# ScalarE takes over the second step's rows of ten of the 32 pairs, in an attention and mixture-of-experts kernel on one core

## The chip, the cores and the metric

One Trainium2 chip, one core of it. The metric is device time in microseconds, the median of several executions. The engines are called by the names of the profile: PE (TensorE matmul), PEld (its weight load), DVE (VectorE), ACT (ScalarE), POOL (GpSimd), SP (SyncE, which only starts DMAs here).

## The reference

Two layers in a row, both on 1024 rows (2 batches of 512) of 256 numbers. The first is attention with a causal mask and a GEGLU, and matters here only as what comes before. The second is a mixture of experts:

```python
logits = flat @ router_w.T
scores = jnp.sqrt(jax.nn.softplus(logits))
_, idx = jax.lax.top_k(scores + expert_bias, K)          # K = 4 of E = 32 experts
topv = jnp.take_along_axis(scores, idx, axis=1); topv = topv / (topv.sum(...) + 1e-20)
def _clamped_swiglu(x, wg, wu, wd):
    g = jnp.clip(x @ wg.T, -7.0, 7.0)
    u = jnp.clip(x @ wu.T, -7.0, 7.0)
    return jax.nn.silu(g) * u @ wd.T
out = sum over experts of probs * _clamped_swiglu(flat, ...) + _clamped_swiglu(flat, shared ...)
x = _layernorm(x + out)
```

`wg` and `wu` are 128x256, `wd` is 256x128, all f32. The result must have about f32's accuracy.

## The kernel before

Each matmul against weights is done in three passes on f16: every f32 number is split in a high part and a low part, and high x high, high x low and low x high are summed (`three`, L515). The experts' weights lie in `w_hi` and `w_lo`, split beforehand.

The 4096 (row, expert) choices are sorted by expert. An expert's rows are worked in steps of W = 128, a last step of an expert may run over into the next one's rows, and there are 64 steps at most, which makes 32 pairs. Four units of two tiles for the shared expert come ahead of them, so unit u = pair + 4 (SHARED = 4). Which expert a step has, and at which row it begins, is known only on the chip: these numbers are loaded into registers, and every address that depends on one is worked out in the engine's sequencer just ahead of the instruction (`bass.ds(...)`; FUSED_REGOPS and ALU_OP in the trace).

The work is a pipeline over slots s = 0 to 39. In each slot every engine does its part of several units, in an order that is written out by hand. An engine works strictly in this order. For slots 7 to 15, to which most of the change belongs, it is:

- POOL (L469 to L477): indirect DMAs fetch the rows in sorted order, two tiles of 128 rows for each b, ahead of everything.
- PE (L784 to L805): `gate_up_mm(s)` (12 matmuls of 256 columns: two steps, two halves of the contraction, three passes), `turn_rows(s - 1)` (four transposes of fetched rows), `turn_h(s - 1)` (two transposes), `down_mm(s - 2)` (12 matmuls of 128 columns).
- DVE (L1216 to L1247): `clip(s)` (L1148), `low_rows(s - 2)` (L1116, the low half of the transposed rows), `low_h_of(s - 1)` (L1159), `gate_times_up(s)` (L1154), `stage(s + 2)` (L1139). In slot 6 the order is another one: `low_rows(3)`, `low_rows(4)`, `stage` of pairs 3 and 4, and only then `clip(6)`; behind `gate_times_up(6)` comes `shared_rows(3)` (L1168), which `down_mm(5)` in slot 7 waits for (L701).
- ACT (L1523 to L1539): `high_rows(s - 2)` (L1482), `high_h_of(s - 1)` (L1493, waits for `turn_h`), `silu(s)` (L1487, waits for `clip`), and `put(s - 3, 0)`, `put(s - 3, 1)` (L1498, which bring the result of `down_mm` from PSUM to its place in `yd`). `low_rows` waits for `high_rows` of the same b, `high_rows` for `turn_rows`.

`stage(u)` copies the rows of a pair out of `xd`, where all transposed rows lie in order (four parts: two chunks, high and low), to the buffer `xw[u % 2]`, whose address is fixed. The first step goes to columns 0 to 127 of each part, the second to 128 to 255: two copies of 128x512 f16. It waits for `xt_ready` (the rows are all there, by `low_rows`) and for `gu_done` (the matmuls that read this buffer before are done). `gate_up_mm(u)` reads `xw[u % 2]` and waits for `staged` (L677) and for `clipped`.

Pairs 0 to 3 are staged in slot pair + 3, all others (from LATE = 4) in slot pair + 2; pairs 4 to 13 thus in slots 6 to 15, and their gate/up matmuls are in slots 8 to 17. `turn_rows` ends with slot 16.

`down_mm(s - 2)` in slot s waits for `y_put` (L699): both puts of slot s - 1 must be done, since they empty the bank that it writes.

Of the kernel before, what the change touches and what calls it, by code (L numbers as in the profile page):

```python
# [12 lines left out]
ACT = mybir.ActivationFunctionType  # L13
# [14 lines left out]
W = P  # L28
# [3 lines left out]
SHARED = T // 2  # L32
# [35 lines left out]
def attn_moe_program(nc, x, consts, small, rbias, expand, project, router, experts, out):  # L68
# [4 lines left out]
    with ExitStack() as ctx:  # L73
# [3 lines left out]
        def sem(name):  # L77
            return ctx.enter_context(nc.semaphore(name))
# [36 lines left out]
        def w_slot(e):  # L115
# [77 lines left out]
        xd = front[:, 0:2 * WIDE].bitcast(F16).rearrange("p (a n) -> p a n", a=2 * DC)  # L193
        yd = middle[:, 0:2 * WIDE].rearrange("p (c n) -> p c n", c=DC)
        xw = [oh[:, :, :, :].rearrange("p t k e -> p (t k e)").rearrange("p (a n) -> p a n", a=2 * DC),
              logit_work[:, 4 * D:6 * D].bitcast(F16).rearrange("p (a n) -> p a n", a=2 * DC)]
# [96 lines left out]
        xth_ready = sem("xth_ready")  # L293
        xt_ready = sem("xt_ready")
        staged = sem("staged")
        gu_done = sem("gu_done")
        clipped = sem("clipped")
        silu_ready = sem("silu_ready")
# [53 lines left out]
        LATE = 4  # L352

        def twos_needed(pair):

            return min(TWOS, ceil((pair + 1) * 2 * W / (2 * P))) if pair >= 0 else 0
# [12 lines left out]
        def turned_in(slot):  # L369

            pairs = [p for p in range(PAIRS) if slot == (p + 1 if p >= LATE else p + 2)]
            return [b for p in pairs for b in range(twos_needed(p - 1), twos_needed(p))]

        def staged_in(slot):

            return [p for p in range(PAIRS) if slot == (p + 2 if p >= LATE else p + 3)]

        def turned_back_in(slot):

            pair = slot - 4 - SHARED  # L380
            return range(twos_final(pair - 1), twos_final(pair)) if 0 <= pair < PAIRS else range(0)
# [6 lines left out]
        def hh_of(u):  # L388

            return rings[:, (16 + (u - 2) * 2) * P:(18 + (u - 2) * 2) * P] if 2 <= u < SHARED else hh[:, u % 2, :]  # L390
        LAST_SLOT = UNITS + 4

        MOST = 20

        def halves_of(u):

            if u < SHARED:
                return [gu[:, u % 2, half * 2 * P:(half + 1) * 2 * P].rearrange("p (i n) -> p i n", i=2) for half in range(2)]
            steps = gu[:, u % 2, :].rearrange("p (i h n) -> p i h n", i=2, h=2)
            return [steps[:, :, half, :] for half in range(2)]  # L400
# [104 lines left out]
        def _(pe):  # L505
# [9 lines left out]
            def three(dst, lefts, rights, chunks_ready=None):  # L515


                n = len(lefts)
                for c in range(n):
                    if chunks_ready is not None:  # L520
                        pe.wait_ge(hlo_ready, chunks_ready + c)
                    for a_, b_ in ((0, 0), (0, 1), (1, 0)):
                        mm = pe.matmul(dst, lefts[c][a_], rights[c][b_], start=(c == 0 and a_ + b_ == 0),  # L523
                                       stop=(c == n - 1 and a_ == 1))
                return mm
# [122 lines left out]
            def weights_of(expert, at, n):  # L648

                cols = slice(expert * WE + at, expert * WE + at + n) if isinstance(expert, int) else bass.ds(expert + at, n)  # L650
                return [w[:, cols] for w in (w_hi, w_lo)]
# [23 lines left out]
            def gate_up_mm(u, experts):  # L675

                pe.wait_ge(staged, u - SHARED + 1)  # L677
                pe.wait_ge(clipped, u - 1)
                for i, expert in enumerate(experts):
                    rows = slice(i * W, (i + 1) * W)  # L680
                    mm = three(bank[GU[u % 2]][:, i * 2 * P:(i + 1) * 2 * P],
                               [[xw[u % 2][:, part * DC + c, rows] for part in range(2)] for c in range(DC)],
                               [weights_of(expert, c * 2 * P, 2 * P) for c in range(DC)])
                mm.then_inc(gu_done, 1)
# [98 lines left out]

            for s in range(LAST_SLOT):  # L784
                pair = s - SHARED
# [38 lines left out]
        def _(dve):  # L824
# [296 lines left out]
            def load_first_rows(pair, n):  # L1121
                _, values = nc.values_load_multi_w_load_instructions(
                    r_row[0:1, 2 * pair:2 * (pair + n)], engines=[mybir.EngineType.DVE], min_val=0, max_val=ROWS,
                    skip_runtime_bounds_check_because="the rows were bounded where they were counted")
                for i in range(2 * n):
                    first_rows[2 * pair + i] = values[i]

            def stage(u):

                pair = u - SHARED  # L1130
                if pair == 0:
                    dve.wait_ge(pad_ready, 1)
                if pair == MOST:
                    load_first_rows(MOST, PAIRS - MOST)
                dve.wait_ge(xt_ready, twos_needed(pair))
                if u >= SHARED + 2:
                    dve.wait_ge(gu_done, u - 1)
                for i in range(2):
                    ins = dve.tensor_copy(xw[u % 2][:, :, i * W:(i + 1) * W], xd[:, :, bass.ds(first_rows[2 * pair + i], W)])  # L1139
                ins.then_inc(staged, 1)  # L1140

# [73 lines left out]

            for s in range(LAST_SLOT):  # L1216
                early = s <= LATE + 2
# [16 lines left out]
                if not early:  # L1234
                    for pair in staged_in(s):
                        stage(SHARED + pair)
# [70 lines left out]
        def _(act):  # L1307
# [172 lines left out]
            def high_rows(b):  # L1480
                act.wait_ge(xt_done, b + 1)
                act.activation(xd[:, 0:DC, 2 * b * P:2 * (b + 1) * P], bank[XT[b % 2]][:, :].rearrange("p (c n) -> p c n", c=DC),  # L1482
                               ACT.Copy).then_inc(xth_ready, 1)

            def silu(u):
                act.wait_ge(clipped, u + 1)
                act.activation(sg[:, u % 2, :].rearrange("p (i n) -> p i n", i=2), halves_of(u)[0],  # L1487
                               ACT.Silu, scale=1.0 if u < SHARED else 1.0 / UP).then_inc(silu_ready, 1)

            def high_h_of(u):  # L1490
                act.wait_ge(dn_done, max(u - 2, SHARED))
                act.wait_ge(hturned, u - SHARED + 1)
                act.activation(hTs[:, u % 3, 0, :], bank[HT[u % 2]][:, 0:2 * P], ACT.Copy).then_inc(hth_ready, 1)  # L1493

            def put(u, i, row):
                act.wait_ge(dn_done, u + 1)
                act.wait_ge(y_put, 2 * (u - SHARED) + i)
                act.activation(yd[:, :, bass.ds(row, W)],  # L1498
                               bank[DN[u % 2]][:, i * DC * W:(i + 1) * DC * W].rearrange("p (c n) -> p c n", c=DC),
                               ACT.Copy, scale=1.0 / (UP * UP)).then_inc(y_put, 1)  # L1500

            def take_back(b):
                act.wait_ge(yt_done, b + 1)
                if b >= 4:
                    for i in range(2):
                        act.wait_ge(homed[(2 * b + i) % AHEAD], 16 * (b // 4))
                act.activation(ring_twos[b % 4], bank[YT[1]][:, :].rearrange("p (i d) -> p i d", d=D), ACT.Copy).then_inc(y_odd, 1)

            rows_of = {}

            def step_values(pair, n):
                _, rows = nc.values_load_multi_w_load_instructions(
                    r_row[0:1, 2 * pair:2 * (pair + n)], engines=[mybir.EngineType.Activation], min_val=0, max_val=ROWS,
                    skip_runtime_bounds_check_because="the rows were bounded where they were counted")
                for i in range(n):
                    rows_of[pair + i] = rows[2 * i:2 * i + 2]

            for u in range(SHARED):
                silu(u)
            act.wait_ge(te_loaded, 2)  # L1520
            step_values(0, MOST - 4)
            step_values(MOST - 4, 4)
            for s in range(LAST_SLOT):  # L1523
                done = s - 3 - SHARED
                if done == MOST:
                    step_values(MOST, PAIRS - MOST)
                for b in turned_in(s - 1):
                    high_rows(b)
                if SHARED < s <= UNITS:
                    high_h_of(s - 1)  # L1530
                if SHARED <= s < UNITS:
                    silu(s)
                if 0 <= done < PAIRS:
                    put(s - 3, 0, rows_of[done][0])
                for b in turned_back_in(s):
                    if b % 2:
                        take_back(b)
                if 0 <= done < PAIRS:
                    put(s - 3, 1, rows_of[done][1])  # L1539
# [96 lines left out]
```

## Time and profile before

| | us |
|---|---|
| median of 3 runs | 247.15 (246.21 to 248.19) |
| the profiled execution | 246.04 |
| its span, first to last instruction | 244.2 |
| PE busy in the span | 195.9 (80%) |
| DVE busy | 186.5 (76%) |
| ACT busy | 139.8 (57%) |
| POOL busy | 70.3 (29%) |

The span is what the rows' times count from; the execution takes 1.8 us more than its span. The slots of the mixture of experts run from about 112 to 207 us. The page's chain that ended last gives PE 43% of the span, DVE 24%, ACT 12%; TensorE's granted clock is full in nearly all of the slots.

### The profile page before, as it was taken

To read this page: it belongs to the slowest core of one execution; us is meant where nothing else is said; L and a number is where in the kernel's file an instruction comes from. 1 tells how busy PE (TensorE), PEld (TensorE's weight loads), DVE (VectorE), ACT (ScalarE), POOL (GpSimd) and SP (SyncE) were. 2 spreads that over 40 slices of the span, in tenths; PEclk is the share of its full clock that TensorE was granted. 3 is DMA by queue.
4 is the path that set the end of the run, shared out by engine and by line. 5 is a ranking of instruction groups with operands and counts; after the bars stand their busy time and mean duration, and the time that the engine had idled before them with its cause. 6 is when DMAs were issued, how large, how long until landed. Compare 5 with 4: busy or idle time off the path is not lost.

```text
span 244.2 us, 5093 instructions
## 1 busy us (share of the span) xinstructions
PE 195.9 (80%) x1504; PEld 154.0 (63%) x1504; DVE 186.5 (76%) x506; ACT 139.8 (57%) x337; POOL 70.3 (29%) x77
## 2 busy tenths in 40 slices
PE   0399987698998597984789999999799998662950
PEld 0235433577996385763678999888788896541630
DVE  2889988889998869987688989976878775300894
ACT  2779996956886432331146776754465556602573
POOL 0000000050000000047777786000665766650000
PEclk9999999799999769599999999999999999987696
DMA  6895679433468200003333331000131222128933
GB/s 178 332 389 169 224 219 311 131 118 120 141 190 269 89 16 0 0 24 100 102 105 105 110 109 46 1 4 3 64 111 56 97 96 103 67 107 270 349 111 129
DMA packets 17016, 31.54 MB, mean 129 GB/s; under 512 B 2528, under 2 KB 10080, under 8 KB 16992
## 3 DMA queue, kind: packets, MB, share of 16 engines
q1 hardware_dynamic: 13920, 22.84, 28.5%
q0 software_dynamic: 3072, 8.39, 10.8%
q8 instruction: 14, 0.23, 0.4%
q14 instruction: 10, 0.08, 0.1%
HBM read 24.93 MB, written 6.29 MB: 128 GB/s over the span
## 4 chain that ended last, share of the span: by engine, by line
PE 43%; DVE 24%; ACT 12%; issue 7%; DMA 6%; POOL 6%; POOLq 0%; ACTq 0%; DVEq 0%; SPq 0%
PE bank L523 25%; DVE w_lo L848 5%; ACT w_hi L1331 3%; DVE front L1266 3%; PE bank L693 3%; PE bank L658 3%; PE bank L593 3%; POOL choice_rows L500 2%; PE bank L644 2%; POOL logit_work L475 2%; PE bank L634 2%; DMA w_hi<-choice_rows 2%; POOL cst L475 2%; PE bank L579 1%; DMA front<-in_x 1%
## 5 line engine op out<-in xcount | busy, mean ns | idle before, releaser
L1148 DVE TENSOR_SCALAR rings<-bank 128x512 f32<-128x512 f32 x36 | 24.7, 688 | 8.5 <-PE bank L523 8.1
L1493 ACT ACTIVATE rings<-bank 128x256 f16<-128x256 f32 x32 | 12.3, 383 | 31.3 <-PE bank L693 31.3
L1498 ACT ACTIVATE middle<-bank 128x256 f32 x64 | 24.4, 381 | 4.8 <-ACT middle L1498 4.7
L523 PE MATMUL bank<-rings,w_hi 128*128 128x128 f16 x256 | 26.1, 220 | 0.1
L523 PE MATMUL bank<-w_hi,oh 128*128 x128 | 23.7, 273 | 2.4 <-DVE rings L1148 1.6
L500 POOL DMA_INDIRECT choice_rows<-logit_work,home x16 | 16.0, 997 | 29.6 <-DVE logit_work L1176 25.9
L523 PE MATMUL bank<-rings,w_lo 128*128 128x128 f16 x128 | 23.8, 219 | 0.0
L523 PE MATMUL bank<-w_hi,logit_work 128*128 x128 | 23.6, 273 | 0.0
L475 POOL DMA_INDIRECT logit_work<-x_rows,token x16 | 16.2, 1010 | 24.8 <-DVE token L1104 20.2
L848 DVE SCALAR_TENSOR_TENSOR w_lo<-front,w_hi 128x768 f16<-128x768 f32 x24 | 22.2, 947 | 0.7 <-ACT w_hi L1331 0.6
L523 PEld LDWEIGHTS bank<-rings,w_hi 128*128 x256 | 20.0, 98 | 2.0 <-issue 0.9
L1331 ACT ACTIVATE w_hi<-front 128x768 f16<-128x768 f32 x24 | 19.7, 834 | 2.0 <-DMA front<-in_experts 1.9
L1487 ACT ACTIVATE rings<-rings 128x256 f32<-128x256 f32 x36 | 14.9, 413 | 9.0 <-DVE rings L1148 8.5
L1159 DVE TENSOR_TENSOR rings<-bank,rings 128x256 f16<-128x256 f32 x32 | 13.5, 420 | 6.8 <-ACT rings L1493 6.7
L820 PE MATMUL bank<-front,cst 128*128 128x256 f32 x32 | 10.7, 488 | 9.1 <-ACT front L1547 8.9
L523 PE MATMUL bank<-w_hi 128*128 128x512 f16 (+1 forms) x36 | 14.9, 414 | 3.3 <-DVE w_lo L863 2.1
L462 POOL COPY middle<-sc 128x4096 f16<-128x4096 f16 x1 | 3.6, 3593 | 48.5 <-DVE rings L942 48.5
L523 PE MATMUL bank<-w_lo,logit_work 128*128 x64 | 17.4, 273 | 0.0
L523 PE MATMUL bank<-w_lo,oh 128*128 x64 | 17.4, 272 | 0.0
L500 POOL DMA_INDIRECT choice_rows<-cst,home x16 | 15.8, 986 | 5.7 <-issue 4.3
L475 POOL DMA_INDIRECT cst<-x_rows,token x16 | 15.4, 964 | 4.9 <-issue 3.3
L1154 DVE TENSOR_TENSOR rings<-rings 128x256 f32<-128x256 f32 x36 | 15.1, 418 | 1.3 <-ACT rings L1487 0.9
(194 smaller groups left out, 511.0 us busy)
## 6 DMA issues: line engine op xcount, KB each, us to landing
front<-in_experts SPq DMA_DIRECT2D x24, 384.0 KB, 3.5
w_hi<-choice_rows SPq DMA_DIRECT2D x8, 512.0 KB, 7.6
logit_work<-in_experts SPq DMA_DIRECT2D x8, 384.0 KB, 3.9
front<-in_x SPq DMA_DIRECT2D x2, 512.0 KB, 4.6
x_rows<-z_sb SPq DMA_DIRECT2D x8, 128.0 KB, 2.8
out<-front SPq DMA_DIRECT2D x8, 128.0 KB, 1.7
cst<-in_consts SPq DMA_DIRECT2D x1, 740.5 KB, 7.6
middle<-in_expand SPq DMA_DIRECT2D x1, 576.0 KB, 4.9
```

The lines of the kernel that those rows point to most:

```text
L475: pool.indirect_dma_start(ring_twos[j // 2 % 4][:, j % 2, :], None, x1_dram.ap(), bass.IndirectOffsetOnAxis(ap=token[:, j:j + 1], axis=0)) ...
L500: pool.indirect_dma_start(y_dram.ap(), bass.IndirectOffsetOnAxis(ap=home[:, j:j + 1], axis=0), ring_twos[j // 2 % 4][:, j % 2, :], None).t ...
L523: mm = pe.matmul(dst, lefts[c][a_], rights[c][b_], start=(c == 0 and a_ + b_ == 0), stop=(c == n - 1 and a_ == 1))
L820: mm = pe.matmul(bank[t][:, 0:D], ident, weighted[:, t % 4, k, :], start=False, stop=(k == 1))
L848: dve.scalar_tensor_tensor(out=w_lo[:, cols], in0=w_slot(e), scalar=UP, in1=w_hi[:, cols], op0=ALU.mult, op1=ALU.subtract).then_inc(wlo_re ...
L1148: dve.tensor_scalar(gu[:, u % 2, :], source[:, :], most, -most, ALU.min, ALU.max).then_inc(clipped, 1)
L1154: dve.tensor_tensor(hh_of(u).rearrange("p (i n) -> p i n", i=2), sg[:, u % 2, :].rearrange("p (i n) -> p i n", i=2), halves_of(u)[1], ALU. ...
L1159: dve.tensor_tensor(hTs[:, u % 3, 1, :], bank[HT[u % 2]][:, 0:2 * P], hTs[:, u % 3, 0, :], ALU.subtract).then_inc(ht_ready, 1)
L1331: act.activation(w_hi[:, e * WE:(e + 1) * WE], w_slot(e), ACT.Copy, scale=UP).then_inc(whi_ready, 1)
L1487: act.activation(sg[:, u % 2, :].rearrange("p (i n) -> p i n", i=2), halves_of(u)[0], ACT.Silu, scale=1.0 if u < SHARED else 1.0 / UP).the ...
L1493: act.activation(hTs[:, u % 3, 0, :], bank[HT[u % 2]][:, 0:2 * P], ACT.Copy).then_inc(hth_ready, 1)
L1498: act.activation(yd[:, :, bass.ds(row, W)], bank[DN[u % 2]][:, i * DC * W:(i + 1) * DC * W].rearrange("p (c n) -> p c n", c=DC), ACT.Copy, ...
```

## The change

The copy of the second step's rows goes from DVE to ACT for pairs 4 to 13, with a semaphore of its own. On ACT it stands behind `silu` and ahead of the first `put` of its slot. The rest of the pairs are staged by DVE as before.

```diff
+        staged_by_act = sem("staged_by_act")
...
+        SHARED_STAGING = range(LATE, 14)
...
             def gate_up_mm(u, experts):
                 pe.wait_ge(staged, u - SHARED + 1)
+                if u - SHARED in SHARED_STAGING:
+                    pe.wait_ge(staged_by_act, SHARED_STAGING.index(u - SHARED) + 1)
                 pe.wait_ge(clipped, u - 1)
...
                 if u >= SHARED + 2:
                     dve.wait_ge(gu_done, u - 1)
-                for i in range(2):
+                for i in range(1 if pair in SHARED_STAGING else 2):
                     ins = dve.tensor_copy(xw[u % 2][:, :, i * W:(i + 1) * W], xd[:, :, bass.ds(first_rows[2 * pair + i], W)])
                 ins.then_inc(staged, 1)
...
+            def stage_second(pair):
+                u = pair + SHARED
+                act.wait_ge(xt_ready, twos_needed(pair))
+                act.wait_ge(gu_done, u - 1)
+                act.activation(xw[u % 2][:, :, W:2 * W], xd[:, :, bass.ds(rows_of[pair][1], W)],
+                               ACT.Copy).then_inc(staged_by_act, 1)
...
                 if SHARED <= s < UNITS:
                     silu(s)
+                for pair in staged_in(s):
+                    if pair in SHARED_STAGING:
+                        stage_second(pair)
                 if 0 <= done < PAIRS:
                     put(s - 3, 0, rows_of[done][0])
```

`rows_of`, the registers with the first rows, is loaded on ACT already, for the puts.

## Rows read from the trace of the kernel before

**Rows 1.** Windows: us; busy us (count) of PE, PEld, DVE, ACT, POOL; PEclk, DMA share, GB/s.
```profile
125.16:152.96 27.80, 27.75 (x314) 25.67 (x312) 25.05 (x64) 18.27 (x50) 20.22 (x25) 1.00 0.32 92
```

**Rows 2.** Chain of work that ended last, in order of time: start us, us, what.
```profile
127.89 0.22 PE bank L693 x2
...
128.16 2.57 PE bank L523 x24
...
136.65 1.98 PE bank L523 x24
...
154.66 0.71 PE bank L523 x12
...
155.44 1.48 PE bank L523 x12
```

**Rows 3.** Timeline of DVE: start us, us, engine, line, operation [idle before, releaser].
```profile
125.31 0.49 DVE L1139 COPY oh<-front 128x512 f16 x2
125.72 0.69 DVE L1148 TENSOR_SCALAR rings<-bank 128x512 f32<-128x512 f32 x1
...
127.23 0.68 DVE L1168 SCALAR_TENSOR_TENSOR z_sb<-bank,z_sb 128x512 f32<-128x512 f32 x1
...
136.03 0.69 DVE L1148 TENSOR_SCALAR rings<-bank 128x512 f32<-128x512 f32 x1 [0.22 <-PE bank L523]
136.64 0.68 DVE L1116 TENSOR_TENSOR front<-bank,front 128x512 f16<-128x512 f32 x1
...
137.90 0.49 DVE L1139 COPY oh<-front 128x512 f16 x2
```

**Rows 4.** Timeline of ACT, same columns.
```profile
126.44 0.42 ACT L1487 ACTIVATE rings<-rings 128x256 f32<-128x256 f32 x1 [0.63 <-DVE rings L1148]
...
136.75 0.38 ACT L1493 ACTIVATE rings<-bank 128x256 f16<-128x256 f32 x1 [0.63 <-PE bank L693]
137.03 0.41 ACT L1487 ACTIVATE rings<-rings 128x256 f32<-128x256 f32 x1
137.33 0.38 ACT L1498 ACTIVATE middle<-bank 128x256 f32 x1
137.88 0.39 ACT L1498 ACTIVATE middle<-bank 128x256 f32 x1 [0.17 <-ACT middle L1498]
138.16 0.59 ACT L1482 ACTIVATE front<-bank 128x512 f16<-128x512 f32 x1
...
153.69 0.38 ACT L1498 ACTIVATE middle<-bank 128x256 f32 x1 [0.17 <-ACT middle L1498]
```

**Rows 5.** Timeline of PE: the first gate/up matmul of slots 8, 10, 12, 17.
```profile
129.25 0.28 PE L523 MATMUL bank<-w_hi,oh 128*128 x1
...
134.52 0.27 PE L523 MATMUL bank<-w_hi,oh 128*128 x1
...
139.79 0.27 PE L523 MATMUL bank<-w_hi,oh 128*128 x1
...
152.97 0.27 PE L523 MATMUL bank<-w_hi,logit_work 128*128 x1
```

**Rows 6.** Waits in PE's sequencer (PEldq) by source line: two in slot 8, one in slot 10.
```profile
L689 PEldq EVENT_SEMAPHORE  x1: 51/51/51, 130.3 to 130.3; - x1
...
L699 PEldq EVENT_SEMAPHORE  x1: 51/51/51, 130.4 to 130.4; - x1
...
L699 PEldq EVENT_SEMAPHORE  x1: 51/51/51, 138.3 to 138.3; - x1
```

**Rows 7.** Groups of ACT instructions by line and shape, whole span.
```profile
L1493 ACT ACTIVATE rings<-bank 128x256 f16<-128x256 f32 x32 | 12.3, 383 | 31.3 <-PE bank L693 31.3
L1482 ACT ACTIVATE front<-bank 128x512 f16<-128x512 f32 x16 | 9.3, 591 | 4.2 <-PE bank L634 4.2
...
L1345 ACT ACTIVATE w_hi<-middle 128x512 f16<-128x512 f32 x4 | 2.5, 630 | 0.1
...
L1469 ACT ACTIVATE middle<-sc 128x1024 f16<-128x1024 f16 x1 | 1.0, 1039 | 0.0
```

## The prediction

> **What bounds the kernel now.** I first looked at the windows over the stretch in which pairs 4 to 13 are staged and multiplied. PE is busy 27.75 of 27.80 us there at full granted clock, DVE 25.05, ACT only 18.27 [rows 1]. The chain of waits says the same: from 128.16 on it is almost wholly PE's, and two slots take 5.27 us (134.52 to 139.79), 2.64 each: 1.98 of gate/up and down matmuls, 0.22 for `turn_h`, the rest for `turn_rows` [rows 2, 5]. So work taken off DVE is not itself on the path. DVE in slot 10 waits 0.22 us for PE before its clip (136.03), and its two copies (0.49 us, so 0.20 from the first to the second) end 138.39, while pair 8 is needed on PE only at 139.79 [rows 3, 5].
>
> The timeline of ACT shows where ACT's part is tight. In slot 10 it waits 0.63 us for PE's `turn_h`, then does `high_h_of` (136.75), `silu` (137.03), the two `put`s (137.33, 137.88) and `high_rows` (138.16) [rows 4]. The second put ends 138.26, and PE's sequencer passes L699, the wait of `down_mm` for it, at 138.3: 0.04 behind the put, so it had been standing there. The first gate/up matmul after that `down_mm` starts at 139.79 [rows 5, 6]. So PE is full, but its sequencer, which reads the waits and works out the experts' addresses, is released by the put only shortly ahead.
>
> How much shortly? Two places in the trace show PE without that lead. In slot 7 `down_mm` is released by `shared_rows` (L1168, end 127.91) and the next gate/up starts at 129.25, 1.34 later [rows 3, 5]. In slots 16 and 17 the put of 153.69 ends 154.07 and gate/up of slot 18 starts 155.44, 1.37 later, although PE's own work from 152.97 would be done at 152.97 + 1.98 + 0.22 = 155.17 [rows 2, 4, 5]. In slot 10 the distance is 139.79 - 138.26 = 1.53. Hence a put has 1.53 - 1.34 = 0.19 us to spare before PE loses time.
>
> **The change part by part.**
>
> *DVE, one copy and its address less in ten slots.* 0.20 us each. In slots 7 to 15 it is worth nothing: DVE waits for PE's matmuls before its clip anyway and would wait 0.2 longer. In slot 6 it is worth something: there the copies of pair 4 stand ahead of the clip (125.31, then 125.72), ACT's silu waited 0.63 for that clip, and L1168, which releases `down_mm` of slot 7, comes behind it [rows 3, 4]. Those 24 matmuls took 2.57 instead of 1.98 [rows 2]. L1168 ends 0.20 earlier, at 127.71.
>
> *PE, one wait more ahead of ten gate/ups.* Two waits that follow each other in slot 8 start at 130.3 and 130.4, and each lasts 0.051 [rows 6]. So the ends are 0.05 and, since those starts are rounded, 0.15; I take 0.10. While the sequencer leads it is hidden; without the lead it counts. For slot 8: 127.71 + 1.34 + 0.10 = 129.15, against 129.25: 0.10 gained. The copies themselves are ready more than 1 us before PE asks, so this wait holds nothing up for its value.
>
> *ACT, one copy more ahead of the first put.* No row shows this copy. Its nearest row is L1345, 128x512 from SBUF into f16, 0.630; an ACT instruction gives way to the next about 0.10 before it ends (136.75 + 0.38 against 137.03), so 0.53. Ends: 0.28 (L1493, half the elements, 0.383) and 0.94 (L1469, twice the elements, f16 on both sides, 1.039); L1482, the same size from PSUM, lies between at 0.49 [rows 4, 7]. I take 0.53. The copy also waits for `low_rows` of its own slot, which in slot 10 runs 136.64 to 137.32, and its address comes after that wait: 0.13 (ends 0.05, and 0.17, the gap between the puts at 137.71 and 137.88). So it starts 137.45 instead of the put at 137.33. Both puts, and `high_rows` behind them, come 0.12 + 0.53 = 0.65 late. ACT's idle 0.63 + 0.17 per slot is no cover, since most of it lies ahead of `high_h_of`, before the work that the copy depends on.
>
> *What PE makes of it.* Let G(s) be the start of gate/up in slot s. `low_rows` starts G + 2.12 (136.64 - 134.52). Then: its 0.68, the gap 0.13, the copy 0.53, put to put 0.55, the second put 0.38, release to gate/up 1.34 + 0.10. Sum: G(s+2) cannot be before G(s) + 5.83, where it is 5.27 now. The loop closes over two slots, so each two slots cost 0.56.
> Even slots: G(8) = 129.15, G(10) = 134.98 (now 134.52), G(12) = 140.81, G(14) = 146.64, G(16) = 152.47 (now 134.52 + 3 x 5.27 = 150.33): 2.14 late. Odd slots: `low_rows` of slot 9 waits a little for the late `high_rows` (133.45 + 0.59 + 0.05 = 134.09), so G(11) = 134.09 + 0.68 + 0.13 + 0.53 + 0.55 + 0.38 + 1.44 = 137.80, and G(17) = 137.80 + 3 x 5.83 = 155.29, now 152.97: 2.32 late. Slot 16 has no copy on ACT, so G(18) comes from PE and its sequencer: 155.29 + 2.35 = 157.64, against 155.44: 2.2 late. From there the program is as before and every later step hangs on PE's progress, so I carry the 2.2 to the end.
>
> The profiled execution took 246.04 us, of which the span is 244.2; after it I expect a span of 246.4 and 248.2 in all. The median of the runs, 247.15, lies 1.1 above; with 2.2 added it is 249.35.
> The bounds: the copy enters four times on the even chain. At 0.28 it gives 2.2 - 4 x 0.25 = +1.2, at 0.94 +3.8.
>
> **The rivals.**
>
> *B, the late put is hidden.* The sequencer is further ahead than I read, PE has queued work enough, and nothing moves. For it: PE shows no idle in slots 9 to 16. Against it: 155.44, where PE was late by 0.27 behind a put. The time: 247.15, at best 0.1 less.
> The Trainium skill ("TensorE: Matmul & The Clock Gate", the section on the array's architectural detail) gives TensorE's queue a depth of 64 instructions, with weight loads pulled ahead. By that rule the queue would hold most of a slot (30 matmuls and 30 weight loads) and a put 0.65 late would not be seen, which is this rival; the late gate/up at 155.44 [rows 2] disagrees.
>
> *C, not slower.* The stall of slot 7 (2.57 against 1.98) shrinks by the 0.20 that DVE gives, or goes with 0.6, and nothing comes against it. It needs a put less than 0.19 - 0.10 = 0.09 late, so a copy that fits between silu and put; from there on B and C decide, above it A does. 246.5 to 246.95.
>
> *D, ACT and DVE become the bound.* A round `high_rows`, `low_rows`, copy, two puts, `high_rows` takes 0.59 + 0.05 + 0.68 + 0.13 + 0.53 + 0.55 + 0.28 = 2.81 per slot, just under the 2.92 of the loop above. With a copy of 0.94 it is 3.22, and eight slots cost 8 x (3.22 - 2.64) = 4.6: 251.8. For it: no row has this strided f16 source with a register's address. Against it: L1345 and L1469 lie on one line of time over elements, and 512 elements sit on its 0.63.
>
> That the change does not do what it says I leave at nothing: the copy and wait are plain in the diff.
>
> **How the numbers follow.** A (my forecast, own range 248.35 to 250.95): 0.64. B: 0.14. C: 0.06. D: 0.16. The range goes from B's 246.9 to 251.3, inside D; outside are C's lower part and some two thirds of D. One per cent, 2.5 us, is about what a measurement of this kernel can tell from no change. A at +2.2 lies just under it: four tenths of A are over, which is 0.26, and D 0.16: slower 0.42. Same: 0.38 of A, 0.14 of B and 0.03 of C, 0.55. Faster by over 1% leaves 0.03, for a gain that I can't price.
>
> **What would show it.** Right: first gate/up matmuls of slots 8 to 17 5.83 us apart by twos; the second put ending some 4.4 after G instead of 3.74; a new ACT group of ten, near 0.63 each; L1139 54 times, not 64; PE with idle marked "issue" before down or gate/up in slots 9 to 16; L1168 of slot 6 at 127.0; from slot 18 on the old distances. Wrong: PE still 2.64 a slot with late puts (then B); a copy of 0.9 or a `low_rows` that waits for `high_rows` in every slot (D); puts hardly later (C).

## The result, and the profile after

| | before | changed |
|---|---|---|
| median, us | 246.21 (11 runs, 245.53 to 248.19) | 247.48 (11 runs, 247.03 to 248.57) |
| span of the profiled execution, us | 244.2 | 245.8 |

The ratio is 1.0045, with a 95% interval of 1.0025 to 1.0064: 1.1 us slower (0.6 to 1.6). The forecast was 2.2 us slower. The direction, the place and the mechanism are as forecast; the size is half, and 1.1 lies just under the forecast's own bounds of +1.2 to +3.8. In these runs the kernel before has a median of 246.21, where the three that the forecast started from had 247.15.

The windows of slots 8 to 17, before and changed (from the first gate/up matmul of slot 8 to that of slot 17: us, busy us and count of PE, PEld, DVE, ACT, POOL, granted clock, DMA share, GB/s):

```profile
129.25:152.97 23.72, 23.72 (x271) 22.46 (x271) 21.12 (x54) 15.97 (x44) 17.14 (x22) 1.00 0.31 91
```

```profile
128.88:154.55 25.67, 25.67 (x271) 22.67 (x271) 19.53 (x46) 22.08 (x55) 16.18 (x22) 1.00 0.28 81
```

The kernel before does these nine slots in 152.97 - 129.25 = 23.72 us [rows 5], the changed one in 25.67, at the same granted clock. ACT is busy for 86% of them now, and for 67% before. Note that PE's busy time still equals the window: its matmuls only start further apart, and each is counted to its modelled end. The bare busy share would say that nothing waits here, and the idle marked "issue" that the forecast named as a sign does not appear. What tells is the distance between first matmuls. Timeline of PE, the first gate/up matmuls of slots 7, 10, 11, 12, 16, 17, 18:

```profile
125.62 0.28 PE L526 MATMUL bank<-w_hi,logit_work 128*128 x1
...
134.56 0.28 PE L526 MATMUL bank<-w_hi,oh 128*128 x1
...
137.37 0.28 PE L526 MATMUL bank<-w_hi,logit_work 128*128 x1
...
140.30 0.28 PE L526 MATMUL bank<-w_hi,oh 128*128 x1
...
151.72 0.28 PE L526 MATMUL bank<-w_hi,oh 128*128 x1
...
154.55 0.28 PE L526 MATMUL bank<-w_hi,logit_work 128*128 x1
...
156.88 0.28 PE L526 MATMUL bank<-w_hi,oh 128*128 x1
```

In the kernel before, the matmul of slot 7 starts at 125.97:

```profile
125.97 0.28 PE L523 MATMUL bank<-w_hi,logit_work 128*128 x1
```

134.56 to 140.30 is 5.74 for two slots, and so it goes on to 151.72 (2 x 5.71); before it was 5.27 [rows 5]. In the chain of waits (start us, us, what) the time is in the gate/up and down matmuls themselves, alternately 2.31 and 2.11 instead of 1.98, while the transposes between them keep their 0.44 and 0.22:

```profile
133.78 2.31 PE bank L526 x24
136.09 0.44 PE bank L637 x4
136.52 0.22 PE bank L698 x2
136.74 2.11 PE bank L526 x24
```

Timeline of ACT, from the second put of slot 9 to `high_rows` of slot 11 (L1505 is `high_h_of`, L1499 `silu`, L1494 the new copy, L1510 the puts, L1487 `high_rows`; compare [rows 4]):

```profile
135.66 0.38 ACT L1510 ACTIVATE middle<-bank 128x256 f32 x1 [0.17 <-ACT middle L1510]
...
136.84 0.38 ACT L1505 ACTIVATE rings<-bank 128x256 f16<-128x256 f32 x1 [0.31 <-PE bank L698]
137.12 0.41 ACT L1499 ACTIVATE rings<-rings 128x256 f32<-128x256 f32 x1
137.53 0.63 ACT L1494 ACTIVATE oh<-front 128x512 f16 x1
138.06 0.37 ACT L1510 ACTIVATE middle<-bank 128x256 f32 x1
138.60 0.39 ACT L1510 ACTIVATE middle<-bank 128x256 f32 x1 [0.17 <-ACT middle L1510]
138.88 0.59 ACT L1487 ACTIVATE front<-bank 128x512 f16<-128x512 f32 x1
```

In the kernel before the second put starts 137.88 - 134.52 = 3.36 after its slot's first gate/up matmul [rows 4, 5], here 138.60 - 134.56 = 4.04, and it ends 4.43 after it, where some 4.4 was forecast. And the second put of slot 9 ends 135.66 + 0.38 = 136.04, and gate/up of slot 11 starts 137.37, 1.33 later: PE has no lead left. The ten copies are the groups (by line and shape) of

```profile
L1494 ACT ACTIVATE logit_work<-front 128x512 f16 x5 | 3.2, 630 | 0.4 <-DVE front L1121 0.3
L1494 ACT ACTIVATE oh<-front 128x512 f16 x5 | 3.1, 627 | 0.0
```

so 0.63 each, and the put follows 0.53 behind the copy's start (138.06 - 137.53). Both are the forecast's figures.

DVE, slot 6 and slot 10 (L1144 copies, L1153 clip, L1173 `shared_rows`, L1121 `low_rows`; compare [rows 3]):

```profile
124.53 0.49 DVE L1144 COPY logit_work<-front 128x512 f16 x2
124.93 0.52 DVE L1144 COPY oh<-front 128x512 f16 x1
125.37 0.67 DVE L1153 TENSOR_SCALAR rings<-bank 128x512 f32<-128x512 f32 x1
...
126.87 0.69 DVE L1173 SCALAR_TENSOR_TENSOR z_sb<-bank,z_sb 128x512 f32<-128x512 f32 x1
...
136.12 0.69 DVE L1153 TENSOR_SCALAR rings<-bank 128x512 f32<-128x512 f32 x1 [0.74 <-PE bank L526]
136.73 0.68 DVE L1121 TENSOR_TENSOR front<-bank,front 128x512 f16<-128x512 f32 x1
...
137.99 0.28 DVE L1144 COPY oh<-front 128x512 f16 x1
```

In slot 10 `low_rows` starts as before 0.61 behind the clip, and only one copy follows (137.99). In slot 6 three copies are there instead of four, but the third took 0.52 instead of 0.29: the clip comes 0.44 behind its start, where a step from copy to copy is 0.20. What was saved is spent. More of this below.

### The profile page after: what moved, and what is told of

Its sections match the earlier page's. It is cut to its first block, busy times and chain, and to the rows that moved or that the text cites. A ratio compares the mean times of both kernels' runs of the same rounds, so it can differ in the third digit from the quotient of the medians.

```text
span 245.8 us, 5103 instructions
## 1 busy us (share of the span) xinstructions
PE 195.8 (80%) x1504; PEld 153.3 (62%) x1504; DVE 184.4 (75%) x496; ACT 146.0 (59%) x347; POOL 69.6 (28%) x77
## 4 chain that ended last, share of the span: by engine, by line
PE 47%; DVE 24%; ACT 12%; issue 7%; DMA 5%; POOL 2%; DVEq 0%; POOLq 0%; ACTq 0%; SPq 0%
PE bank L526 26%; DVE w_lo L853 4%; PE bank L825 4%; ACT w_hi L1336 3%; PE bank L596 3%; PE bank L637 3%; PE bank L698 3%; PE bank L647 2%; POOL choice_rows L503 2%; PE bank L674 2%; DMA w_hi<-choice_rows 2%; PE bank L582 1%; DMA front<-in_x 1%; DMA front<-in_experts 1%; DVE front L1271 1%
## 5 line engine op out<-in xcount | busy, mean ns | idle before, releaser
L1153 DVE TENSOR_SCALAR rings<-bank 128x512 f32<-128x512 f32 x36 | 24.7, 688 | 11.6 <-PE bank L526 11.3
L1505 ACT ACTIVATE rings<-bank 128x256 f16<-128x256 f32 x32 | 12.3, 384 | 26.2 <-PE bank L698 25.7
L1510 ACT ACTIVATE middle<-bank 128x256 f32 x64 | 24.3, 380 | 4.5 <-ACT middle L1510 4.5
L478 POOL DMA_INDIRECT logit_work<-x_rows,token x16 | 15.5, 966 | 24.6 <-DVE token L1109 20.1
L1499 ACT ACTIVATE rings<-rings 128x256 f32<-128x256 f32 x36 | 14.8, 412 | 10.3 <-DVE rings L1153 9.9
L825 PE MATMUL bank<-front,cst 128*128 128x256 f32 x32 | 11.2, 513 | 9.2 <-ACT front L1562 9.2
L526 PE MATMUL bank<-w_hi 128*128 128x512 f16 (+1 forms) x36 | 14.4, 399 | 4.6 <-DVE w_lo L868 2.2
L526 PEld LDWEIGHTS bank<-w_hi,oh 128*128 128x128 f16 x128 | 12.4, 97 | 6.5 <-issue 4.8
```

Source lines behind the costliest of these rows:

```text
L478: pool.indirect_dma_start(ring_twos[j // 2 % 4][:, j % 2, :], None, x1_dram.ap(), bass.IndirectOffsetOnAxis(ap=token[:, j:j + 1], axis=0)) ...
L825: mm = pe.matmul(bank[t][:, 0:D], ident, weighted[:, t % 4, k, :], start=False, stop=(k == 1))
L1153: dve.tensor_scalar(gu[:, u % 2, :], source[:, :], most, -most, ALU.min, ALU.max).then_inc(clipped, 1)
L1510: act.activation(yd[:, :, bass.ds(row, W)], bank[DN[u % 2]][:, i * DC * W:(i + 1) * DC * W].rearrange("p (c n) -> p c n", c=DC), ACT.Copy, ...
```

## The experiments

Theory P is the forecast's: ACT's copy makes both puts late, PE's sequencer waits for the second put with almost no time to spare, and every two slots close this loop once. The rivals are that ACT's load or PE's new wait costs as such (H), and that the loss belongs to one end of the range. All ratios are to the kernel before, run beside each other; its median was 246.2 to 246.6 throughout. "Slots 8 to 17" is the time between the first gate/up matmuls of these two slots in one profiled execution of each kernel: 23.72 before, 25.67 changed.

| kernel | median | ratio (95%) | slots 8 to 17 |
|---|---|---|---|
| changed | 247.48 | 1.0045 (1.0025 to 1.0064) | 25.67 |
| e1, copy behind the puts | 245.91 | 0.9983 (0.9962 to 1.0003) | 23.72 |
| e2, copy on ACT only | 247.99 | 1.0062 (1.0041 to 1.0084) | 25.84 |
| e3, two waits more | 248.68 | 1.0097 (1.0070 to 1.0123) | 26.31 |
| e4, half of the pairs | 247.26 | 1.0036 (1.0021 to 1.0052) | 24.69 |
| e6, no second copy | 246.64 | 0.9994 (0.9978 to 1.0010) | 23.72 |
| e7, changed, one put first | 243.93 | 0.9894 (0.9873 to 0.9914) | 23.72 |
| e8, before, one put first | 243.73 | 0.9903 (0.9876 to 0.9929) | 23.72 |
| e9, copy ahead | 246.35 | 0.9989 (0.9973 to 1.0006) | 23.72 |
| e10, copy of 256 on ACT only | 247.26 | 1.0029 (1.0005 to 1.0053) | 24.97 |
| e11, copy of 128 on ACT only | 247.15 | 1.0030 (1.0004 to 1.0055) | 24.54 |
| e12, before, both puts first | 243.43 | 0.9871 (0.9829 to 0.9913) | 23.72 |
| e13, changed, both puts first | 243.39 | 0.9861 (0.9820 to 0.9902) | 23.72 |

**e1: the same copy, behind the puts.**

```diff
-                for pair in staged_in(s):
-                    if pair in SHARED_STAGING:
-                        stage_second(pair)
                 if 0 <= done < PAIRS:
                     put(s - 3, 0, rows_of[done][0])
...
                 if 0 <= done < PAIRS:
                     put(s - 3, 1, rows_of[done][1])
+                for pair in staged_in(s):
+                    if pair in SHARED_STAGING:
+                        stage_second(pair)
```

> The changed kernel with one move: ACT's copy stands behind the second put of its slot instead of ahead of the first. Theory P (the copy costs because it makes the two puts 0.65 us late, and PE's sequencer waits for them): the second put ends 3.7 after the slot's first gate/up matmul as in the kernel before, two slots take 5.27 us again, and the whole is within 0.3 us of the kernel before (246.2). Rival H (the hand-over itself costs: ACT's added load or PE's wait for ACT): 1.0 to 1.3 us above the kernel before, as the changed kernel is, and two slots take 5.7.

Timeline of ACT in slot 10 of e1:

```profile
136.60 0.38 ACT L1505 ACTIVATE rings<-bank 128x256 f16<-128x256 f32 x1
136.88 0.41 ACT L1499 ACTIVATE rings<-rings 128x256 f32<-128x256 f32 x1
137.19 0.38 ACT L1510 ACTIVATE middle<-bank 128x256 f32 x1
137.73 0.38 ACT L1510 ACTIVATE middle<-bank 128x256 f32 x1 [0.17 <-ACT middle L1510]
138.01 0.62 ACT L1494 ACTIVATE oh<-front 128x512 f16 x1
138.53 0.59 ACT L1487 ACTIVATE front<-bank 128x512 f16<-128x512 f32 x1
```

ACT does the same work, and PE waits for the same semaphore, but the puts (137.19 and 137.73) come directly behind `silu`, and the copy (138.01) behind them. Slots 8 to 17 take 23.72, to the hundredth as before, and the whole is by its ratio 0.4 us below the kernel before (0.9 below to 0.1 above). H is out: neither the load on ACT nor PE's wait for it costs anything here. `high_rows` comes 0.5 later than before, counted from the slot's first gate/up (138.53 - 134.38 = 4.15, before 138.16 - 134.52 = 3.64), and that costs nothing either. So the cause is the place of the copy, ahead of the puts.

**e2, e10, e11: the copy alone, in three sizes.** DVE makes both copies as before, PE waits for DVE alone, and ACT's copy goes to a part of `rings` that nobody reads.

```diff
+        idle = rings[:, 22 * P:24 * P].bitcast(F16)
...
+                act.activation(idle[:, :].rearrange("p (a n) -> p a n", a=2 * DC), xd[:, :, bass.ds(rows_of[pair][1], W)],
+                               ACT.Copy).then_inc(staged_by_act, 1)
...
+                for pair in staged_in(s):
+                    if pair in SHARED_STAGING:
+                        stage_second(pair)
                 if 0 <= done < PAIRS:
                     put(s - 3, 0, rows_of[done][0])
```

> The kernel before, in which DVE still makes both copies and PE waits for DVE alone; ACT makes the same copy in the same place, but into a part of rings that nobody reads. Theory P: the puts are as late as in the changed kernel, two slots take 5.7 us, and the whole is 1.1 to 1.7 us above the kernel before (the changed kernel's loss, without whatever DVE's lighter load gives back). Rival H with PE's wait as the cost: as the kernel before, within 0.3 us.

> As e2 (the kernel before, with a copy on ACT alone that nobody reads), but the copy is half as large: 128x256 instead of 128x512. Theory P with the 0.19 us that a put has to spare: such an instruction passes ACT in 0.31 (0.413 less 0.10), so the puts are 0.12 + 0.31 = 0.43 late, 0.24 too much per two slots: 5.51 for two slots, 1.0 to 1.1 more over slots 8 to 17, and the whole 0.6 to 1.0 above the kernel before. Rival (the sheer presence of a copy that waits for low_rows costs, whatever its size): as e2, 1.5 above.

> The same with 128x128: 0.21 on ACT, the puts 0.33 late, 0.14 too much: 5.41 for two slots, 0.6 more over slots 8 to 17, and the whole 0.2 to 0.6 above the kernel before. If there were no spare time, two slots would take 5.60.

First gate/up matmuls of slots 12 and 14, of e2, of e10 and of e11:

```profile
140.69 0.28 PE L527 MATMUL bank<-w_hi,oh 128*128 x1
...
146.41 0.28 PE L527 MATMUL bank<-w_hi,oh 128*128 x1
```

```profile
140.35 0.28 PE L527 MATMUL bank<-w_hi,oh 128*128 x1
...
145.86 0.28 PE L527 MATMUL bank<-w_hi,oh 128*128 x1
```

```profile
140.21 0.28 PE L527 MATMUL bank<-w_hi,oh 128*128 x1
...
145.61 0.28 PE L527 MATMUL bank<-w_hi,oh 128*128 x1
```

Two slots take 5.72, 5.51 and 5.40, against 5.27; from slot 8 to slot 16 the mean is 5.73, 5.52 and 5.40. Expected were 5.7, 5.51 and 5.41, worked out as 5.27 + 0.12 + the copy's step - 0.19. So the 0.19 us that a put has to spare, read off as 1.53 - 1.34 in one slot of the trace, is right to 0.02 there, and so is the rule that the excess is paid once per two slots. Slot 16 to 17 doesn't fit it in e10 and e11: it takes 2.91 and 2.96, where the changed kernel takes 2.83. Behind the last copy, in slot 15, the first put starts 0.44 and 0.45 after the copy's start (e11: 151.20, then 151.65) and not 0.31 and 0.22. So slots 8 to 17 take 24.97 and 24.54, 1.25 and 0.82 more than before, where 1.0 to 1.1 and 0.6 were expected. What held these two puts was not looked into. In the whole e2 is 1.5 us above the kernel before (1.0 to 2.1, expected 1.1 to 1.7) and e10 0.7 (0.1 to 1.3, expected 0.6 to 1.0). The whole of e11, +0.7 us, is a little above the 0.2 to 0.6 that was expected, with an interval of 0.1 to 1.4.

**e3: two waits more on PE.**

```diff
                     pe.wait_ge(staged_by_act, SHARED_STAGING.index(u - SHARED) + 1)
+                    pe.wait_ge(scores_taken, 1)
+                    pe.wait_ge(slotr_ready, 1)
```

> The changed kernel with two more waits ahead of each of the ten gate/ups, for semaphores that were reached long ago. It prices the term that the forecast put at 0.10 us per wait. In the changed kernel's trace the added wait shares one instruction with another. If one more instruction appears per gate/up: 0.10 to 0.12 more per two slots, four and a half times, so 0.5 us above the changed kernel, and two slots take 5.84; with two more instructions 1.0 us and 5.95. If the sequencer has time to spare there: no difference to the changed kernel, within 0.2.

The waits of PE's sequencer ahead of one gate/up, by source line: of e3 (two), of the changed kernel (one) and of the kernel before (one):

```profile
L684 PEldq EVENT_SEMAPHORE  x1: 51/51/51, 141.1 to 141.1; - x1
...
L685 PEldq EVENT_SEMAPHORE  x1: 51/51/51, 141.2 to 141.2; - x1
```

```profile
L683 PEldq EVENT_SEMAPHORE  x1: 51/51/51, 137.2 to 137.2; - x1
```

```profile
L678 PEldq EVENT_SEMAPHORE  x1: 51/51/51, 139.4 to 139.4; - x1
```

In the changed kernel the new wait has no instruction of its own: between `down_mm` and gate/up the sequencer has one EVENT_SEMAPHORE (L683), as before the change (L678). Which instruction took the wait in, the trace doesn't say. The two further waits of e3 bring one more instruction (L684), 0.1 ahead of the other. That one costs: slots 8 to 17 take 26.31, 0.64 more than in the changed kernel, 0.14 per closing of the loop, and two slots 5.85, where 5.84 was expected with one more instruction. Between the medians lie 1.2 us, where 0.5 was expected; the profiled spans differ by 0.9 (246.7 and 245.8). What the rest is stays open.

**e4: the dose.** `range(LATE, 9)` instead of `range(LATE, 14)`.

> Pairs 4 to 8 only instead of 4 to 13. Theory P: the loss grows by 0.23 us a slot from slot 8 on, so at the first gate/up of slot 12 it stands 0.9 above that of slot 8 and grows no more; the whole is 0.4 to 0.7 us above the kernel before, about half of the changed kernel's loss. A rival that has the loss at the beginning or the end of the range (slot 6, slots 17 and 18) alone: the same as the changed kernel, 1.1 to 1.3.

From slot 8 to slot 12 it takes 11.51 us (before 10.54), from there on 2.64 a slot again: 0.97 late at slot 13 and 0.97 at slot 17. The loss is made slot by slot, and stops with the gate/up of slot 12, which hangs by `down_mm` of slot 11 on the puts of slot 10, the last behind a copy. The whole is 0.9 us above the kernel before (0.5 to 1.3), near those 0.97 and more than the expected 0.4 to 0.7, which was half of the changed kernel's whole loss. In its profiled execution slot 17 to slot 18 took 0.28 more than before; by slot 35 that is given back (0.98 late there).

**e6: DVE's relief alone.** The changed kernel without `stage_second` and without PE's wait for it; the second step's rows of ten pairs are not placed.

> The changed kernel without ACT's copy and without PE's wait for it: the second step's rows of pairs 4 to 13 are not put in place at all, so this part of the work is left out. It shows what DVE's lighter load is worth alone. Theory P with the forecast's reading of DVE: 0.2 us in slot 7 and nothing in slots 8 to 17 (5.27 per two slots), so 0.1 to 0.3 us below the kernel before. Rival (DVE's load is part of the bound, and the changed kernel loses less than the copy on ACT costs because of it): two slots below 5.2, and 0.5 us or more below the kernel before.

By its ratio it is 0.15 us faster, with an interval from 0.5 faster to 0.2 slower, so no difference in the whole is shown. Slots 8 to 17 take 23.72: there DVE's copies were hidden behind PE, as the forecast had it.

**e9: the copy ahead of `high_h_of`.**

```diff
+                for pair in staged_in(s - 1):
+                    if pair in SHARED_STAGING:
+                        stage_second(pair)
                 if SHARED < s <= UNITS:
                     high_h_of(s - 1)
```

> The changed kernel with ACT's copy one slot later and ahead of high_h_of, in the 0.63 us in which ACT waits for PE's turn_h. Theory P: the copy's 0.53 fits in that wait, the puts stay where they are in the kernel before, and the whole is 0 to 0.3 us below it (slot 7 gains its 0.2 if DVE's relief counts). If ACT's load as such costs: as the changed kernel, 1.0 to 1.3 above. A smaller loss, 0.2 to 0.5, would say that the copy overruns the wait.

Timeline of ACT in its slot 10:

```profile
136.27 0.63 ACT L1494 ACTIVATE logit_work<-front 128x512 f16 x1
137.02 0.39 ACT L1505 ACTIVATE rings<-bank 128x256 f16<-128x256 f32 x1
...
137.61 0.38 ACT L1510 ACTIVATE middle<-bank 128x256 f32 x1
138.15 0.39 ACT L1510 ACTIVATE middle<-bank 128x256 f32 x1 [0.17 <-ACT middle L1510]
```

The copy (136.27) lies in the time in which ACT waited for PE, `high_h_of` (137.02) is ready on time, and the puts stay where they were: the second starts 138.15 - 134.79 = 3.36 after the slot's first gate/up matmul, as before. In the whole e9 is 0.3 us below the kernel before (0.7 below to 0.15 above), as expected.

**e7, e8, e12, e13: the puts first.** If PE waits for the puts, they can go where ACT is idle: they need only `down_mm` of the slot before, which PE finishes ahead of the `turn_h` that ACT waits for. e8 is the kernel before with

```diff
+                if 0 <= done < PAIRS:
+                    put(s - 3, 0, rows_of[done][0])
                 if SHARED < s <= UNITS:
                     high_h_of(s - 1)
                 if SHARED <= s < UNITS:
                     silu(s)
-                if 0 <= done < PAIRS:
-                    put(s - 3, 0, rows_of[done][0])
```

e7 is the changed kernel with the same move; e12 (before) and e13 (changed) move the second put too; `take_back` stays behind `silu`.

> The changed kernel with the first put of every slot ahead of high_h_of and silu, in the time in which ACT waits for PE's turn_h. Theory P: the second put follows the copy after 0.53 instead of 1.08 us, so it is only 0.1 later than in the kernel before and inside its 0.19 to spare; slots 8 to 17 take 5.27 per two, and slots 17 to 21, which have no turn_rows and where PE is late behind a put (155.44), gain 0.2 to 0.5 in all. In all 0.2 to 0.8 us below the kernel before. Rival (the copy on ACT costs wherever it stands, or the early put holds up high_h_of): above the kernel before by 0.5 or more.

> The kernel before with the first put ahead of high_h_of and silu, and nothing else. Theory P: no gain in slots 8 to 16, where PE is full, and 0.2 to 0.5 in slots 17 to 21. In all 0.1 to 0.5 us below the kernel before, and within 0.3 of the changed kernel with the same move. If the puts are not what PE waits for in slots 17 to 21: the kernel before within 0.1.

> The kernel before with both puts (and take_back behind them) ahead of high_h_of and silu. Theory P: PE is released still earlier in slots 17 to 35, so it is at least as fast as with one put moved (2.6 us below the kernel before). Against it: the two puts need 0.8 us with the wait between them, ACT has 0.63, so high_h_of comes up to 0.3 late, and with it silu and DVE; then it is slower than with one put moved.

> The changed kernel with the same move. Theory P: the copy now stands behind both puts and delays only high_rows; ACT is full (0.53 more a slot), so it is as fast as the same move without the change, within 0.4 us. If ACT's load becomes the bound: 0.5 or more above it, and two slots above 5.3.

By their ratios e8 is 2.4 us faster than the kernel before, e7 2.6, e12 3.2 and e13 3.4. With one put moved 0.1 to 0.8 was expected, and the place of the gain tells why. From slot 17 to slot 22 e12 takes 11.79 us instead of 12.31, and e7 and e8 take 11.79 and 11.78: 0.5, the upper end of what was expected there. But from slot 22 to slot 35, where `turn_back` waits for the puts as well (L639), e12 takes 35.23 instead of 36.93, 1.7 less, and e7 and e8 1.4 less. The expectations had left this out. ACT in slot 10 of e12, and PE's chain in slot 29:

```profile
136.18 0.39 ACT L1498 ACTIVATE middle<-bank 128x256 f32 x1 [0.17 <-ACT middle L1498]
137.20 0.38 ACT L1493 ACTIVATE rings<-bank 128x256 f16<-128x256 f32 x1 [0.63 <-PE bank L693]
```

```profile
186.11 0.44 PE bank L644 x4
186.55 0.22 PE bank L693 x2
186.76 1.98 PE bank L523 x24
```

The second put (136.18) is done before `turn_h` is, and in slots 24 to 35 nearly every slot is at PE's own 1.98 + 0.44 + 0.22, where the kernel before had up to 2.92. With the puts out of the way no cost of the change is seen: e13 and e12 have ratios of 0.9861 and 0.9871, each known to 0.4%, and both take 23.72 for slots 8 to 17. That a reordering on ACT alone helps both kernels is what theory P says.

## Where the forecast was right, and why it was twice too large

Step by step, in the order of the prediction:

- *What bounds the kernel* (PE full, its sequencer released by the put shortly ahead): shown, by e1 against the changed kernel, which differ only in the place of the copy, and by the three sizes.
- *DVE's relief is worth nothing in slots 7 to 15*: shown by e6, with 23.72 in slots 8 to 17. *In slot 6 it is worth 0.20*: the term is right in e1, e4 and e7, where slot 7 takes 3.07 or 3.08 instead of 3.28 (the first gate/up matmuls of slots 7 and 8), and absent in the profiled executions of the changed kernel (3.26), e6 (3.30), e9 (3.27) and e13 (3.29). There the third copy of slot 6 took 0.52. A copy did so in e8 and e12 too, whose DVE has the four copies of before: their slot 7 took 3.53. So it is a hit or miss of 0.2 us on top of both kernels and no property of the change. One run has a long slot 7 without such a copy, e11 with 3.50; why is open.
- *ACT's copy*: taken were 0.53 and, from the end of `low_rows` to its start, 0.13; measured 0.53 and 0.12 (137.53 less 136.73 + 0.68).
- *PE, one wait more, 0.10*: this step failed. The wait has no instruction of its own and cost nothing that can be seen: release to gate/up took 1.33 in slot 10, not 1.44, and 1.32 in slot 7 (`shared_rows` ends 126.87 + 0.69 = 127.56, gate/up starts 128.88), where the forecast started from 1.34. The term was counted in every closing of the loop, so it made G(s+2) = G(s) + 5.83 out of the measured 5.71 to 5.73. From the first gate/up of slot 7 to that of slot 17 the forecast has 155.29 - 125.97 = 29.32, and 154.55 - 125.62 = 28.93 were measured: 0.39 less, which is the term in the four closings on this chain (slots 11, 13, 15, 17). The mechanism was right; this term was mis-sized, a small constant times four.
- *Slot 17 to 18*: 0.12 back was forecast, 0.14 came. Counted from slot 7, slot 18 is 1.79 late, where 2.2 was forecast; 0.4 of the difference is the wait.
- *From there the 2.2 is carried to the end*: this did not hold either. The median is 1.1 us higher (0.6 to 1.6), less than the 1.79 of slot 18; in the profiled executions slot 35 is 1.53 late, counted in the same way, and the spans differ by 1.6. Between slots 18 and 35 the changed kernel is 0.26 shorter than the kernel before, e2 0.22 and e3 0.34. But e9 and e1, which are not late at slot 18, are 0.27 and 0.14 shorter there too, and e6 is as long. So it is not shown that these slots give a delay back, and the rest of the distance from 1.79 to 1.1 stays open.

So of the 1.1 us that the forecast was too high, 0.4 is the wait, and 0.7 lies behind slot 18, without a cause that the runs show.

Rival B (hidden) fell: e11's copy, the smallest, still reached PE. The rule of the Trainium skill on the depth of TensorE's queue ("TensorE: Matmul & The Clock Gate", in the section on the array's architectural detail) would hide a put that is late by a fraction of a slot. Here even 0.14 us too much was seen (e11). The trace of before has, from 125 to 155, 90 address steps of PE's sequencer (FUSED_REGOPS) beside 273 matmuls of gate/up and down, one for every third, and the sequencer passes the put's wait at 138.3, when the put has just ended (137.88 + 0.39 = 138.27) [rows 4, 6]. The forecast's 0.04 for this is finer than the row, which is rounded to 0.1. What the queue can hold is not what it holds; that it is the address steps which keep it short was argued from these counts and not tried. Rival D fell, since the copy took 0.63 and `low_rows` follows the clip by 0.61 as before. Rival C's condition, a put less than 0.09 late, was never met in the changed kernel; e1 and e9 show what it would have been: at or just below the kernel before.

## What to carry to other kernels

When an engine with a fixed order has idle time, ask in front of which instruction that time lies. ACT was idle for 0.80 of each 2.64 us slot (0.63 + 0.17), yet a copy behind `silu` and ahead of the puts cost 1.1 us and the same copy ahead of `high_h_of` or behind the puts nothing. A "full" PE can still lose time through its sequencer: compare the release of its last wait with the next dependent matmul in a slot where it has a lead and in one where it has none; the difference is the slack, and here it was right to 0.02 us. And before a small constant is multiplied by the number of rounds of a loop, look up whether it exists at all: here one more wait in the program brought no instruction, and two more after it brought one.

## What the runs showed of the hardware that was not expected

A DVE copy of 128x512 f16 from SBUF to SBUF usually takes 0.29. In slot 6 of six of the kernels one takes 0.52, and each time a POOL DMA_INDIRECT ends while it runs. In the changed kernel (DVE copy [above], 124.93 to 125.45) POOL has

```profile
124.39 0.94 POOL L478 DMA_INDIRECT cst<-x_rows,token  x1 [0.30 <-issue]
```

which ends 125.33, 0.12 ahead of the copy's end. In e8, DVE (two copies in one row, the first the long one) and POOL:

```profile
125.32 0.71 DVE L1139 COPY oh<-front 128x512 f16 x2
```

```profile
124.78 0.94 POOL L475 DMA_INDIRECT cst<-x_rows,token  x1 [0.30 <-issue]
```

POOL's ends 125.72, and the first of the two copies, 0.52 long, 125.84. In e6, e9, e12 and e13 the copy ends 0.11 or 0.12 behind POOL too. In the changed kernel the two copies ahead of the long one ran inside the same POOL instruction but not over its end, and took 0.29. A copy whose usual end lies that far behind POOL's is not longer: the one at 137.99 takes 0.28 and ends 0.11 behind POOL's 138.16. A few other copies take about 0.35 with no such end in them (e1 at 137.79), so this is not all that lengthens a copy. The Trainium skill ("SBUF — State Buffer", "Who interferes with whom") says that DVE in a two-port mode contends with GpSimd for one port pair, and that whoever issues first has it for the whole instruction. The same page's section on a bandwidth-pool intuition gives about 115 ns behind DVE's end for a GpSimd DMA that was blocked by a DVE copy. Here it is the copy that would be blocked, and the 0.11 to 0.12 agree with that figure. The copies that were not held up do not agree with a pair that is held for as long as the profile shows such a POOL instruction. That it is this lock was not tried by an experiment.
